# Shifting the order of work by one group in the first edge stage of a graph network kernel

### Which function is being tuned?

```python
def _L0_gnn_ref(x, edge_index, W1, b1, W2, b2, ...):
    row, col = (edge_index[0], edge_index[1])
    e_in = jnp.concatenate([x[row], x[col]], axis=-1)
    ef = jax.nn.relu(e_in @ ei_w1 + ei_b1) @ ei_w2 + ei_b2
    ew = jax.nn.sigmoid(ef @ ew_w + ew_b)[:, 0]
    out1 = _layernorm(jax.nn.gelu(_gcn(x, W1, b1, row, col, ew), approximate=False), ln1_g, ln1_b)
    ...
h = jnp.maximum(_layernorm(x, axis=-1), 0.0)
x = x + _L0_gnn_ref(h, edge_index, ...)
h = jnp.maximum(_layernorm(x, axis=-1), 0.0)
x = x + _L1_gnn_ref(h, L1_gnn_W, L1_gnn_b, src, dst)
```

### What was edited?

In the first edge stage alone, TensorE computes the table rows of group i+1 (`q_of`) ahead of the counts of group i. VectorE makes the comparisons of group i+1 (`new_hits`) ahead of `take_z` of group i. ScalarE makes the one-hot three groups ahead instead of two, and evicts the counts of the group before the current one; its loop is unrolled by one more pair of steps. Buffers, semaphores, sizes and the programs of GpSimd and SyncE stay as they were.

```diff
--- before.py
+++ after.py
@@ -1008,8 +1008,10 @@
                                     hotT_of(it, par, k, u + 2)
                                 else:
                                     hotT_of(it + 1, 1 - par, k + par, u + 2 - U)
-                            if not update:
-                                new_hits(it, u)
+                            if not update and u + 1 < U:
+                                new_hits(it, u + 1)
+                            elif not update and not last:
+                                new_hits(it + 1, 0)
                             if behind > 0 and u == U - 1:
                                 weigh_hot(it - 1)
                             take_z(it, par, u)
@@ -1031,6 +1033,8 @@
                                 nc.vector.tensor_copy(win[0:ED, s, u, :], wu[:, :])
                         hotT_of(0, 0, 0, 0)
                         hotT_of(0, 0, 0, 1)
+                    else:
+                        new_hits(0, 0)
                     step(0, 0, 0, 0, False)
                     step(1, 1, 0, 1, False)
                     with dve.Fori(0, (STEPS - 3) // 2) as q:
@@ -1132,7 +1136,10 @@
                     def step(it, par, k, first, last):
                         for u in range(U):
                             if not update:
-                                q_of(it, par, k, u)
+                                if u + 1 < U:
+                                    q_of(it, par, k, u + 1)
+                                elif not last:
+                                    q_of(it + 1, 1 - par, k + par, 0)
                                 build_counts(it, u)
                             elif u < U - 1:
                                 t_of(it, par, k, u + 1)
@@ -1148,6 +1155,8 @@
                             degrees_of(it - 1)
                     for s_ in (s_z, s_sum) + ((s_t, s_u) if update else (s_built,)):
                         pe.sem_inc(s_, CREDIT)
+                    if not update:
+                        q_of(0, 0, 0, 0)
                     if update:
                         t_of(0, 0, 0, 0)
                         u_of(0, 0, 0)
@@ -1208,32 +1217,38 @@
                         nc.scalar.activation(uT[:, u % 2, :], pu[u % 2][:, :], ACT.Relu,
                                              bias=eub1[:, 0:1]).then_inc(s_urelu, 1)
 
-                    def step(it, par, k, first, left=3):
+                    def step(it, par, k, first, left=3, second=False):
                         for u in range(U):
-                            if not update and u + 2 < U:
-                                hotT_by_distance(it, par, k, u + 2)
+                            if not update and u + 3 < U:
+                                hotT_by_distance(it, par, k, u + 3)
                             elif not update and left > 1:
-                                hotT_by_distance(it + 1, 1 - par, k + par, u + 2 - U)
+                                hotT_by_distance(it + 1, 1 - par, k + par, u + 3 - U)
                             if update:
                                 relus(it, u)
                             if update and u == 0 and not first:
                                 root_of(it - 1)
                             if u == (2 if update else 0) and not first:
                                 weights_of(it - 1)
-                            if not update:
-                                take_counts(it, u, first)
+                            if not update and u > 0:
+                                take_counts(it, u - 1, first)
+                            elif not update and not first:
+                                take_counts(it - 1, U - 1, first=second)
                     act.preload_act_table(ACT.Sigmoid)
                     if not update:
-                        hotT_by_distance(0, 0, 0, 0)
-                        hotT_by_distance(0, 0, 0, 1)
+                        for u in range(3):
+                            hotT_by_distance(0, 0, 0, u)
                     step(0, 0, 0, True)
-                    with act.Fori(0, (STEPS - 3) // 2) as q:
-                        step(2 * q + 1, 1, q, False)
+                    step(1, 1, 0, False, second=True)
+                    with act.Fori(0, (STEPS - 5) // 2) as q:
                         step(2 * q + 2, 0, q + 1, False)
-                    step(STEPS - 2, 1, STEPS // 2 - 1, False, 2)
-                    step(STEPS - 1, 0, STEPS // 2, False, 1)
+                        step(2 * q + 3, 1, q + 1, False)
+                    step(STEPS - 3, 0, (STEPS - 3) // 2, False)
+                    step(STEPS - 2, 1, (STEPS - 3) // 2, False, 2)
+                    step(STEPS - 1, 0, (STEPS - 1) // 2, False, 1)
                     if update:
                         root_of(STEPS - 1)
+                    else:
+                        take_counts(STEPS - 1, U - 1, False)
                     weights_of(STEPS - 1)
             end_stage()
```

### Where does the old version spend its time?

The page is one execution under the profiler, slowest core; times in us unless marked ns, Lnnn a source line. Parts: engine busy times, 40 slices in busy tenths (PEclk is TensorE's granted clock), DMA queues, the critical chain, the costliest instruction groups (busy, mean ns, idle before and its releaser), DMA issues. The chain is left out here.

```text
span 6706.0 us, 159191 instructions
## 1 busy us (share of the span) xinstructions
PE 5017.7 (75%) x41016; PEld 3350.0 (50%) x41016; DVE 3982.3 (59%) x16487; ACT 2625.9 (39%) x4172; POOL 3582.3 (53%) x4285
## 2 busy tenths in 40 slices
PE   2556555566565658885999999999999578867996
PEld 1222222222222237774666666666666366656885
DVE  4666666666666668885455455555455488883113
ACT  2444444444444435554333334333334255543001
POOL 2777777777777711112777777777777311141000
PEclk6777777777777766667999899999899767768998
DMA  4777777777777747774888777878877477743553
GB/s 111 197 200 201 201 200 201 201 203 200 201 201 200 201 125 220 219 221 127 219 220 220 221 219 222 221 218 222 219 219 220 118 209 220 223 132 139 182 183 124
DMA packets 1122380, 1308.17 MB, mean 195 GB/s; under 512 B 225167, under 2 KB 861175, under 8 KB 1121882
## 3 DMA queue, kind: packets, MB, share of 16 engines
q1 hardware_dynamic: 963882, 882.55, 44.1%
q0 software_dynamic: 155136, 423.83, 25.1%
q10 hardware_dynamic: 3296, 1.04, 0.1%
HBM read 972.33 MB, written 334.56 MB: 195 GB/s over the span
## 5 line engine op out<-in xcount | busy, mean ns | idle before, releaser
L816 POOL DMA_INDIRECT counts<-tab_p,idx x1616 | 1669.9, 1033 | 533.2 <-issue 494.9
L816 POOL DMA_INDIRECT counts<-tab_pr,idx x1616 | 1549.8, 959 | 533.6 <-issue 489.2
L1117 PE MATMUL pz<-tmpb,pieces 96*128 96x64 bf16 x1616 | 130.4, 211 | 966.1 <-DMA counts<-tab_p,idx 635.2
L1453 POOL TENSOR_TENSOR acc<-acc,pieces 128x32 f32 x808 | 198.9, 246 | 1122.9 <-ACT pieces L1330 1020.1
L932 DVE BATCH_NORM_STATS2 st<-pz 128x6 f32<-128x64 f32 x1616 | 252.8, 219 | 867.3 <-PE pz L1088 861.1
L1117 PEld LDWEIGHTS pz<-tmpb,pieces 96*128 96x128 bf16 x1616 | 85.8, 106 | 1206.3 <-issue 1205.9
L1087 PE MATMUL pz<-wz,pieces 96*128 96x65 f32 x3232 | 677.2, 293 | 0.8 <-ACT pieces L1208 0.8
L1088 PE MATMUL pz<-wv,pieces 128*128 128x65 f32 x3232 | 657.9, 287 | 0.0
L921 DVE TENSOR_SCALAR counts<-cell_ids,counts 128x950 bf16<-128x950 f16 x1616 | 652.5, 468 | 0.0
L1208 ACT ACTIVATE pieces<-pu,eub 128x512 f32<-128x512 f32 x404 | 277.8, 688 | 907.8 <-PE pu L1077 903.5
L1087 PEld LDWEIGHTS pz<-wz,pieces 96*128 96x128 f32 x3232 | 518.6, 201 | 99.8 <-issue 97.5
(11 more groups left out here) (325 smaller groups left out, 9015.7 us busy)
## 6 DMA issues: line engine op xcount, KB each, us to landing
kept_d<-counts SPq DMA_DIRECT2D x808, 256.0 KB, 3.1
counts<-kept_d SPq DMA_DIRECT2D x808, 256.0 KB
pieces<-rel_d SPq DMA_DIRECT2D x808, 192.0 KB
counts<-counts_d SPq DMA_DIRECT2D x93, 698.2 KB, 7.5
counts<-srcp_d SPq DMA_DIRECT2D x808, 64.0 KB
counts_d<-tmpb SPq DMA_DIRECT2D x202, 232.8 KB, 4.0
counts<-counts_d SPq DMA_DIRECT2D x31, 931.0 KB, 4.8
counts<-tab_p,idx POOLq DMA_INDIRECT x1616
```

The source lines that it names most:

```text
L816: pool.indirect_dma_start(out=rows[:, par, u, j, 0:width], out_offset=None, in_=table, in_offset=bass.IndirectOffsetOnAxis(ap=idx[:, 2 * h ...
```

### How long did it take before?

| what | value |
|---|---|
| time, median of 3 runs | 6706.05 us (6705.05 to 6710.43) |
| the profiled execution's own time | 6707.73 us |
| its span in the profile | 6706.0 us |
| TensorE matmul busy | 5017.7 us, 75% of the span |
| VectorE busy | 3982.3 us, 59% |
| ScalarE busy | 2625.9 us, 39% |
| GpSimd busy | 3582.3 us, 53% |
| 1000 to 1200 us, within the first edge stage: TensorE / VectorE / ScalarE / GpSimd busy | 116.34 / 133.78 / 81.56 / 152.03 us of 200 |
| the same stretch: granted TensorE clock, DMA share, rate | 0.78, 0.76, 201 GB/s |

### What was expected?

GpSimd's gathers were taken to bound the first edge stage. At most 6 us freed and about 3 us of tail summed to near 0; the coupling added 4 us, and the forecast was 6709 us, range 6682 to 6740.

### Faster or slower?

About level: a run takes 0.18% more time than it did.

The changed kernel takes 6718.16 us (median of 40 runs, 6708.68 to 6734.44); the kernel before, run beside it, 6706.28 us (40 runs, 6694.61 to 6717.24). The ratio is 1.0018, with a 95% interval of 1.0013 to 1.0023: slower by 12 us, a little under 0.2%, with an interval that reaches just past 0.2%. The profiled execution of the changed kernel took 6717.49 us, its span is 6715.7 us.

A forecast was written before the change was run, and what follows sets the result against it.

The forecast's parts named there:

- What bounds the stage: First edge stage: GpSimd, issuing gathers without pause for 994.2 of 1000 us, sets the pace, and the change leaves its work.
- What the earlier starts free: GpSimd's waits for VectorE to hand back a row buffer, 2.9 us per 1000: at most 6 us saved.
- The tail: End of the first edge stage: two count products instead of one follow the last table rows, adding about 3 us.
- The coupling: Gathers starting during VectorE's 16-bit comparisons take 1.22 us, not 0.95; later comparisons add 0.01 us per group, 4 us.
- The faster rival: Later comparisons miss more gather starts, saving 0.1 us per group, 40 us: 6666 us; faster by over 0.2% given 0.22.
- The other extreme: Comparisons hit two gather starts in every group, giving about 6746 us; slower given 0.28.

### Why was the prediction right, and which term was mis-sized?

**The main cause.** The kernel became 12 us slower because GpSimd's gathers in the first edge stage became 11.6 us longer (1669.9 to 1681.5 us for 1616 of them; 1680.9 us in a second profile of the changed kernel). A gather that starts while VectorE compares, or runs an operation with two tensor inputs in SBUF, takes longer. With VectorE's new order 788 gathers instead of 755 start within such work and have 150.4 us of extra length instead of 139.5, and GpSimd, which has no slack in this stage, passes it on. Four kernels bear on the cause. With the four wide comparisons of each group left out, the kernels with and without the change took 6609.17 and 6607.95 us, and their gathers 1570.7 and 1571.1 us, so the loss needs the comparisons. VectorE's new order alone cost 8.2 us (ratio 1.0014, interval 1.0006 to 1.0023); the change with only that order undone stood at 0.9993 (0.9984 to 1.0002).

**What bounds the stage: right.** The prediction said that GpSimd issues gathers without a pause, about 994 of 1000 us. In the changed kernel it is 996.2 of 1000. With the comparisons left out the gathers fell by 98.8 us and the kernel by 95.6 us, nearly one for one.

**What the earlier starts free: right.** The prediction allowed at most 6 us for GpSimd's waits for a row buffer. From 1000 to 2000 us they went from 2.9 to 0.9 us. Taking work ahead on TensorE and ScalarE moved waits about: TensorE's wait for gathered rows went from 249.1 to 330.4 us, which is no loss, as TensorE is not what the stage waits for.

**The tail: right in sign, too large.** About 3 us were expected from a second count product behind the last table rows. From the start of the last gather to the end of the loop the changed kernel needs 1.1 us more (20.6 against 19.5 us).

**The coupling: the right mechanism, the wrong size.** The prediction named the comparisons that lengthen gathers, and put their shift at 0.01 us per group, 4 us, a figure for which it gave no working. The gathers grew by 11.6 us over 404 groups, 0.03 us per group. Two things were missed.

First, the comparisons were taken as the only operations that do it. The second step of `take_z` (`scalar_tensor_tensor`, 32-bit, two tensor inputs in SBUF) does it too: gathers that start in it had 9.9 us of extra time before and 17.6 us after, a rise of 7.7 us, where those that start in the comparisons rose by 5.8 us (97.7 to 103.5). A second profile of the changed kernel has rises of 5.7 and 11.0 us. With VectorE's new order alone the second step of `take_z` stayed at 9.6 us and the comparisons rose to 103.1. The timeline of the kernel before had gathers beside that step that took 0.95 us, but those started ahead of it.

Second, the prediction had the comparisons start some 1.5 us later against the gathers. They do now wait for a count product (315.2 us per 1000, 31.3 before), and the first step of `take_z` follows on them with no wait (0.0 us, 263.7 before). But they didn't move as one. Against the first gather of a group, from 300 to 2300 us, 86% of them started within 1 us of one point in the kernel before; in the changed kernel it is 62%, around nearly the same point (0.2 us behind that gather), so they spread. With VectorE's order alone they did start 1.0 us later. Gathers that start within comparisons went from 520 to 540, and within the second step of `take_z` from 120 to 149.

The page "SBUF — State Buffer" of the Trainium skill, section "Who interferes with whom", says that VectorE and GpSimd share a pair of SBUF ports. VectorE holds it in its two-port modes, and with two SBUF inputs it contends with GpSimd's reads; with at most one SBUF input outside those modes it doesn't. The trace agrees in which operations matter. In the kernel before, gathers that start in the first or third step of `take_z`, in the sums or in the copy of the weights (a PSUM input, or only one input) have 1.1 us of extra time in 320 gathers; those that start in the comparisons, in the second step of `take_z` or in the one-hots for the degree sums have 139.5 us in 755. The four wide comparisons have one tensor input and fit only if they run in a two-port mode, which no row here names. The same section infers that a `tensor_tensor` doesn't hold up the generation of DMA descriptors. Here it does: 50 gathers that started within the weighting of the one-hots, a `tensor_tensor` with both inputs in SBUF, and met no other such operation took 0.21 us more than the median gather, on average. For the two-port modes the page has the loser blocked for the whole instruction; here the extra of a gather that starts in any of the operations named was 0.18 us on average (139.5 / 755), and one such instruction takes 0.42 to 0.69 us.

**The faster rival: not seen.** The prediction gave 6666 us for comparisons that miss the gather starts. They hit 540 gathers in place of 520. The other extreme, 6746 us with two hits in every group, was not seen either: 540 hits are 1.3 per group.

**How much was luck.** The forecast of 6709 us meant a loss of about 3 us, and the loss was 12 us. It stayed within the range, and within 0.2%, because all terms are small against 6706 us; the interval of the ratio, 1.0013 to 1.0023, does not exclude a loss above 0.2%.

**What stays open.** In one set of runs the full change stood 9.7 us above VectorE's order alone, more than the scatter of the runs explains, while in another most of the loss stayed with TensorE's order undone (1.0013, 1.0004 to 1.0022). The profiles lean to the second step of `take_z` as what TensorE's order adds (15.6 and 17.6 us of extra time with both orders, 9.6 with VectorE's alone, 7.7 with TensorE's and ScalarE's), but they are one or two for each kernel. ScalarE's order was not run by itself. Why the new order puts more gather starts into the holding operations, step by step, was not traced.

### What carries over to other kernels?

Where GpSimd's gathers set the pace, a VectorE instruction beside them can have a price that VectorE's own slack doesn't show: the wide comparisons cost this kernel 95.6 us of 6703.54, while VectorE was busy for two thirds of the stage. Before pricing a new order on VectorE, count in the timeline which gathers start within which of its instructions, kind by kind. A wait that grows, as TensorE's for gathered rows from 249.1 to 330.4 us, proves no loss; ask first which engine has no wait at all.

### What did the hardware show that was not expected?

- A gather's length depends on what VectorE runs at its start, not on overlap as such. In the kernel before, 203 gathers without any VectorE work beside them had a mean extra of 0.00 us. So had 230 that started while VectorE was idle and during which comparisons or another operation with two SBUF inputs began. The 293 that started within the wide comparisons (L921) and overlapped nothing else had 0.18 us.
- Holds can add up: in the changed kernel a gather that started at 2376.05 us, in a run of L976 (one-hots for the degree sums), L917 and L921 (comparisons), took 2.38 us, against 0.95 us for the median one. The rows are of the timeline of the changed kernel:

```profile
2375.78 0.68 DVE L976 TENSOR_TENSOR pieces<-iota_row,rel 128x512 bf16<-128x512 f32 x1
2376.05 2.38 POOL L816 DMA_INDIRECT counts<-tab_p,idx  x1 [0.30 <-issue]
...
2376.38 0.41 DVE L917 TENSOR_TENSOR pieces<-pieces,counts 128x512 bf16<-128x512 f16 x1
2376.72 1.59 DVE L921 TENSOR_SCALAR counts<-cell_ids,counts 128x950 bf16<-128x950 f16 x4
2378.23 0.41 DVE L938 TENSOR_TENSOR pieces<-counts,pz 128x256 f32<-128x256 f32 x1
```

The gather ends at 2378.43 us, about when that run gives way to L938, the first step of `take_z`, which reads PSUM.
